# A four-layer graph network: the attention maxima are kept per tile and merged by scans at the end of the pass

## What was changed

`keep` is taken out of the pass. `take` writes each tile's maxima to its own place in a buffer for all tiles, `m_best` (128 x 1616 x 4). At the end four scans, one per head, run along the tiles: `run[t] = max(same[t] * run[t-1], best[t])`, where `same` is 1 if tile t is of the same block as the one before it, and 0 if not. The value at the last tile of a block is then the block's maximum, and 49 copies bring these to `most`, at addresses that come from registers.

For that, `same` is made at the start of the pass from the table of blocks, which SP spreads to all partitions by a DMA, and the number of each block's last tile is kept in `last_tile` by two short steps in the sort. The memset of `most` goes.

```diff
@@ place_key
+    if s == 0:
+        step(v.tensor_scalar(start[0:1, :], last[0:1, :], 1.0, 0.0, ALU.subtract, ALU.max))
+        step(v.tensor_copy(k.last_tile[0:1, :], start[0:1, :]))
@@ attention_tables
-            step(v.memset(k.most[:, :, :], 0.0))
@@ attention_maxima
-        best = [sb(f"m_best{h}", [P, U * HEADS]) for h in range(2)]
+        best = sb("m_best", [P, k.NT, HEADS])
+        run = sb("m_run", [P, k.NT, HEADS])
+        of_tile = sb("m_of_tile", [P, k.BC * P], I32)
+        same = sb("m_same", [P, k.NT])
...
+            sp.dma_start(of_tile[:, :], k.block_dram[s:s + 1, :].to_broadcast([P, k.BC * P])).then_inc(of_tile_in, 16)
...
-                v.tensor_reduce(best[q % 2][:, h * HALF * HEADS:(h + 1) * HALF * HEADS],
+                v.tensor_reduce(best[:, bass.ds(c * U + h * HALF, HALF), :].rearrange("p u h -> p (u h)"),
...
-            def keep(i, q):
-
-                c = i * Q + q
-                at = blocks_of(k, dve, s, c)
-                dve.wait_ge(taken, c * PAIRS + 2 * PAIRS)
-                for u in range(U):
-                    to = k.most[:, bass.ds(at[u], 1), :].rearrange("p a h -> p (a h)")
-                    v.tensor_tensor(to, to, best[q % 2][:, u * HEADS:(u + 1) * HEADS], ALU.max).then_inc(kept, 1)
-                    dve.wait_ge(kept, c * U + (u + 1))
...
-                    if some:
-                        keep(*before)
...
+            dve.wait_ge(of_tile_in, 16)
+            step = Steps(dve, steps)
+            step(v.tensor_copy(same[:, :], of_tile[:, 0:k.NT]))
+            step(v.tensor_tensor(run[:, 1:k.NT, 0], same[:, 1:k.NT], same[:, 0:k.NT - 1], ALU.is_equal))
+            step(v.tensor_copy(same[:, 1:k.NT], run[:, 1:k.NT, 0]))
+            step(v.memset(same[:, 0:1], 0.0))
...
-            keep(k.TURNS - 1, Q - 1)
+
+            dve.wait_ge(taken, k.TURNS * Q * PAIRS + PAIRS)
+            for h in range(HEADS):
+                step(v.tensor_tensor_scan(run[:, :, h], same[:, :], best[:, :, h], 0.0, ALU.mult, ALU.max))
+            for b in range(0, k.NB, k.G):
+                _, at = nc.values_load_multi_w_load_instructions(
+                    k.last_tile[0:1, b:b + k.G], engines=(dve.engine,), min_val=0, max_val=k.NT - 1,
...
+                for j in range(k.G):
+                    last = v.tensor_copy(k.most[:, b + j, :], run[:, bass.ds(at[j], 1), :].rearrange("p a h -> p (a h)"))
+            step(last)
```

More of the change, by code:

```diff
@@ L1310, in attention_maxima @@
         stored = [sem(f"m_stored{q}") for q in range(Q)]
-        near, made, shifted, diag_made, spread_s, taken, kept = (sem(f"m_{n}") for n in ("near", "made", "shifted", "diag_made", "spread", "taken", "kept"))
+        near, made, shifted, diag_made, spread_s, taken = (sem(f"m_{n}") for n in ("near", "made", "shifted", "diag_made", "spread", "taken"))
+        of_tile_in, steps = sem("m_of_tile_in"), sem("m_steps")
         block = ctx.enter_context(nc.Block())
@@ L1414, in _ @@
                 take(k.TURNS - 1, Q - 1, h)
-            keep(k.TURNS - 1, Q - 1)
+            dve.wait_ge(taken, k.TURNS * Q * PAIRS + PAIRS)
[4 more added lines that the diff above has]
+                    k.last_tile[0:1, b:b + k.G], engines=(dve.engine,), min_val=0, max_val=k.NT - 1,
+                    skip_runtime_bounds_check_because="the last tile of a block, and NT tiles hold all edges")
+                for j in range(k.G):
+                    last = v.tensor_copy(k.most[:, b + j, :], run[:, bass.ds(at[j], 1), :].rearrange("p a h -> p (a h)"))
+            step(last)
     k.landed_base += 1 * k.TURNS * 16 * U
@@ L2413, in build @@
             k.tile_block = sb("tile_block", [1, 2, U + k.BC * P], I32)
+            k.last_tile = sb("last_tile", [1, k.NB], I32)
             k.other = [sb(f"other{s}", [P, k.NT + 2 * U], I32) for s in range(2)]
```

## The computation

```python
a_src = jnp.einsum('hnf,f->hn', hp, w_src)
a_dst = jnp.einsum('hnf,f->hn', hp, w_dst)
e = a_src[:, src] + a_dst[:, dst] + fc_b[0]
e = jax.nn.leaky_relu(e, negative_slope=0.2)
seg_max = jax.ops.segment_max(e.T, src, num_segments=n)
e = jnp.exp(e - seg_max.T[:, src])
```

## Where the time went without the edit

| | us |
|---|---|
| median of 3 runs | 29608.59 |
| lowest and highest run | 29582.97, 29622.8 |
| profiled execution, first to last instruction (span) | 29570.9 |
| busy PE, POOL, DVE, ACT | 19304.6, 19962.3, 14123.3, 10123.7 |

### Profiler output for the unedited kernel

One profiled execution on the slowest core, in us unless ns is written; L12 is line 12 of the kernel. 1 busy time (PEld: TensorE's weight loads), 2 busy tenths in 40 slices (PEclk: granted clock), 3 DMA queues, 4 the chain that ended last, 5 costly groups with the idle time before them and its releaser, 6 DMA issues. The chain is left out here.

```text
span 29570.9 us, 552018 instructions
## 1 busy us (share of the span) xinstructions
PE 19304.6 (65%) x125786; PEld 16885.8 (57%) x125787; DVE 14123.3 (48%) x37141; ACT 10123.7 (34%) x24027; POOL 19962.3 (68%) x21448
## 2 busy tenths in 40 slices
PE   0000610788766677733333499899899899899899
PEld 0000300566422277633333389899899899899898
DVE  7700321688788855422222244444444444444444
ACT  0000000355333354333333344444344444344444
POOL 0776775466566677577777677677677677677676
PEclk9999755555699966655555599999899999999999
DMA  2114114788411144311211222222222222222222
GB/s 95 31 29 32 27 29 101 224 240 240 130 25 25 26 125 125 93 26 26 26 26 26 34 71 67 62 70 67 62 69 67 63 69 67 64 68 66 65 69 60
DMA packets 3128329, 2133.91 MB, mean 72 GB/s; under 512 B 2037459, under 2 KB 2626549, under 8 KB 3116567
## 3 DMA queue, kind: packets, MB, share of 16 engines
q1 hardware_dynamic: 2279528, 1072.10, 15.8%
q0 software_dynamic: 736448, 837.95, 12.4%
q10 hardware_dynamic: 109680, 190.99, 1.7%
HBM read 1679.95 MB, written 419.35 MB: 71 GB/s over the span
## 5 line engine op out<-in xcount | busy, mean ns | idle before, releaser
L2057 POOL DMA_INDIRECT e_got<-round_table,e_ring x9384 | 8984.7, 957 | 3690.5 <-issue 3047.8
L2278 DVE SCALAR_TENSOR_TENSOR e_spread<-e_ring,e_nodes,e_got 128x128 f32 x18816 | 5561.1, 352 | 6145.2 <-PE e_outer_ps L2177 3385.4
L2177 PE MATMUL e_outer_ps<-e_ring,e_spread 128*128 x37632 | 5530.2, 292 | 1153.8 <-issue 664.6
L2177 PEld LDWEIGHTS e_outer_ps<-e_ring,e_spread 128*128 128x128 f32 x37632 | 4843.2, 201 | 1273.6 <-issue 1273.6
L2085 ACT ACTIVATE e_outer<-e_outer_ps 128x516 f32<-128x516 f32 x4704 | 2824.1, 600 | 7278.5 <-PE e_outer_ps L2177 7144.6
L2198 PE MATMUL e_sum_ps<-w,e_turned 128*128 128x32 f32 x37632 | 4550.8, 273 | 0.0
L2198 PEld LDWEIGHTS e_sum_ps<-w,e_turned 128*128 128x128 f32 x37632 | 4476.2, 193 | 115.9 <-issue 115.9
L1046 POOL DMA_INDIRECT g_got<-second_table,g_index x3232 | 3082.5, 954 | 931.5 <-issue 741.0
L1871 PE MATMUL g_sums<-g_load,g_hot 128*128 128x64 f32 x6464 | 1566.4, 424 | 2562.1 <-DVEq L1903 2541.2
L1871 PEld LDWEIGHTS g_sums<-g_load,g_hot 128*128 128x128 f32 x6464 | 1438.6, 327 | 2689.8 <-issue 2668.5
L2188 PE MATMUL e_turn_ps<-ident,e_outer 128*128 128x128 f32 x18816 | 2926.6, 280 | 0.0
(11 more groups left out here) (393 smaller groups left out, 22752.2 us busy)
## 6 DMA issues: line engine op xcount, KB each, us to landing
e_ring<-edges_by_node SPq DMA_DIRECT2D x2346, 272.0 KB
e_got<-round_table,e_ring POOLq DMA_INDIRECT x9384
edge_hidden<-h_hidden ACTq DMA_DIRECT2D x404, 256.0 KB, 3.8
a_inner<-edge_hidden SPq DMA_DIRECT2D x404, 256.0 KB
g_got<-second_table,g_index POOLq DMA_INDIRECT x3232, 2.4
s_rows<-edge_attr SPq DMA_DIRECT2D x284, 176.0 KB, 2.7
edges_by_src<-pad ACTq DMA_DIRECT2D x16, 2020.0 KB, 35.0
edges_by_dst<-pad ACTq DMA_DIRECT2D x16, 2020.0 KB, 51.4
```

What stands on the lines that cost most here:

```text
L2057: g_.indirect_dma_start(got[:, u, :], None, k.round_table, bass.IndirectOffsetOnAxis(ap=index, axis=0)).then_inc(landed[q], 16)
L2177: last = t_.matmul(outer_ps[:, to:to + FULL], spread[n % 4][:, x, :], ring[:, bass.ds(at[x], 1), 0:FULL].rearrange("p a f -> p (a f)"), st ...
L2278: last = v.scalar_tensor_tensor(spread[n % 4][:, x, :].rearrange("p (j i) -> p j i", j=NEAR), ends.unsqueeze(2).to_broadcast(wide), nodes[ ...
```

## Measured

Run time went down by 1.2%.

| | before | after |
|---|---|---|
| median of 4 runs each, us | 29597.46 | 29239.2 |
| lowest and highest | 29582.97, 29622.8 | 29234.48, 29265.16 |
| span of the profiled execution | 29570.9 | 29235.3 |
| first gather of the pass to the first instruction behind it | 2462.3 | 2098.3 |
| of it: first to last gather, last gather to the end | 2436.3, 26.0 | 2049.7, 48.5 |

The ratio is 0.9877 (95% interval 0.9863 to 0.9891): faster by about 364 us, with 323 to 405 inside the interval (the two medians differ by 358). The predicted time was 29225 us with a range of 29170 to 29330.

A forecast was written before the change was run, and what follows sets the result against it. DVE was taken to bound the pass, with POOL next. Loop to 2053.4, scans 14.4, copies 10, step 0.5 and start 1, against 2462.3, gave -383 us: span about 29188, plus 37.7 offset, 29225 us; range 29170 to 29330.

The forecast's parts named there:

- Step 1: Attention maxima pass: without `keep`, 1.10 us a chunk, DVE needs 4.67 us and POOL sets the pace at 5.06.
- The thin margin: DVE against POOL over 16 chunks: 80.2 us against 81.0, a margin of 0.8 us.
- the turn's stall: DVE's loop turn, every 16 chunks: 3.0 us idle, taken as code loading; the count assumed none of it goes.
- The 2.5 us for slow matmuls at a turn: PE after each turn of DVE's loop: six matmuls at the 1.2 GHz level, counted as 6 x 0.42.
- Step 2: PE in the shorter round: needs 3.25 us of 3.54, leaving 0.3 for the signal back, so costs nothing.
- Rival A: DVE and PE together stay the pace, 5.2 to 5.6 us a chunk; 29362 us at 5.4; chance 0.16.
- B: Slower by TensorE's clock: at the lower level PE sets the pace, 339 us more, 29948; chance 0.04.
- C: No change, as stores or landings also need 6 us; 29608 plus 25 to 35 for the tail; chance 0.03.
- Step 3: Pass's loop at POOL's pace: last gather starts at 2042.9 us, lands at 2045.3, work behind it ends at 2053.4.
- Step 4: Bare DVE tail: scans 14.4 us, strides up to 4.7 more, copies with loads 10 (5.2 to 17.7), then 0.5.
- Step 5: Pass start: DVE waits for the table (12.0 to 19.5 us) and makes `same`; cost 0 to 5, taken as 1.
- the spans' offset of 37.7 us: Median of the runs shown above the profiled span before; added to the predicted span of 29188 to give 29225.

The follow-up runs named there:

- both are mended: Changed kernel with last-tile numbers loaded four at a time, a densely written comparison, and padding tiles reading 128 different rows; 29200.85 us, ratio 0.9876 to the kernel before.
- the padding spread: Changed kernel, with POOL first overwriting the row numbers of the last 30 tiles by 0 to 127; 29242.57 us, ratio 0.9876 to the kernel before.
- with fours: Changed kernel with register loads of four instead of seven and a densely written comparison without the strided copy; 29225.09 us, ratio 0.9871 to the kernel before.

## Review

### Why the prediction was right

- **Step 1, `keep`, and POOL as the next bound: right.** DVE was left with 4.66 us a chunk (4.67 predicted) and POOL set 5.05 (5.06). The thin margin, 80.2 against 81.0 with the turn's stall as before, was in truth 16 x 0.39 = 6.2 us, as the stall went. That code is loaded was right, that the shorter body stays loaded too; that the load is what DVE waits for holds only behind the chain of maxima. The 2.5 us for slow matmuls at a turn were too much: 0.8 at most is left for them.
- **Step 2, PE: right.** DVE waited 0.8 us for PE up to 9912 us and 1.7 in the whole pass. Rival A is out; so is B, at a granted clock of 0.99 in the pass, the 2.4 GHz level; C too, since POOL waits 3.7 us for DVE and for no store.
- **Step 3, the loop's length: 2049.7 for 2042.9.** At POOL's 5.05 it would have been 2038.5. 3.3 us went into the first gathers beside DVE's work and 7.8 into padding: the waits of 2.9 and 3.1 us, and three more of 0.75 instead of 0.16 behind the index copies. The padding was in no term, and the start's term of 1 us was meant for DVE's delay. Where both are mended it is 2038.2. From the last gather to the end of DVE's last `take` it took 16.3 us instead of 10.5, by the late landing; with the padding spread it took 10.4.
- **Step 4, the tail: the mis-sized term.** Scans 14.2 for 14.4, with nothing extra for reading and writing every fourth word: the 4.7 us by the rule of the Trainium skill, "SBUF — State Buffer", section "Door 1: The DMA port swizzle", that each access to a new 16-byte line pays a penalty, are not there. Copies with their loads and the step to `own` 18.0 for 10.5: I had priced a load of seven by the load of four in the earlier trace rows. The upper end of 17.7 held the copies' 17.5.
- **Step 5, the start: the right size by other means.** The table landed in 4.0 us and not 12 to 19.5; the 1 us taken became 3.3, through POOL.
- **The sum.** -364 for -383 in the pass: 6.8 us more in the loop, 5.8 by the late landing and 7.5 by the copies, less the 1 taken for the start. The profiled spans differ by 335.6, since what stands behind the pass took 32 us longer in that execution: 8.2 of it in the attention layer's scatters (962 ns each on POOL for 958) and 8.7 in the gating layer's gathers (947 for 944). The medians differ by 358. The bounds that the forecast lists add up to 29191 to 29270, a little less than its 29185 to 29275. That the spans' offset of 37.7 us to the median would return was wrong: the profiled execution took 29237.07 us, 1.8 above its span. The 37.7 was the spread of the runs, and so the time fell near the forecast partly by luck.

### What to carry to other kernels

When the engine that sets the pace loses work, count the pace of the next engine from a stretch where it was left alone (a pass's first buffers, a similar stage): that gave 5.06 for 5.05. A tail that is moved out of a loop is bare, and there the small things have to be priced by rows of their own size: the register loads were dearer than the 49 copies. What a backlog covered before (slow landings of padding, a late start) comes into the open when the backlog goes. And before passes are compared to a few us, the duration of one and the same instruction in both executions has to be compared.

### What the runs showed of the hardware

- A load of seven words into DVE's registers took 1.62 us (median), one of four 0.34.
- POOL's gathers had a median of 944 ns in some executions and of 947 in others, in this pass and in the gating layer alike.
- Gathers that read one row of device memory 128 times: 0.76 us a packet, against 0.05 over 128 rows.
- Issuing a gather took up to 3.72 us instead of 0.95 beside a DVE comparison of two SBUF operands and a copy. The Trainium skill, "SBUF — State Buffer", section "Who interferes with whom", names a pair of ports that DVE and GpSimd share: copies and casts can take the pair, and an operation with two SBUF inputs takes its read side. The rows at the start agree in that each gather issued beside the cast, the comparison and the copy was lengthened. That section infers that such an operation doesn't hold up a gather's descriptors. Here it differs: with fours, the gather at 7864.86 us, beside the comparison and a memset of one column, took 1.57 us.
- Writing every fourth word cost a comparison 1.23 us of 3.07, and a scan nothing (3.53 us each; the earlier trace rows has 3.52 for a dense one).
- The loop's branch: 2.8 to 3.3 us on the queue when code has to come, hidden if four long instructions are in hand.
